# Layer norm and recurrent projection after two convolutions: the low part of W gets a PSUM bank of its own, its sum moves to VectorE

### What is the reference?

```python
# x: (32, 64, 56, 56) float32
x = x + conv_block(group_norm(x))        # conv3x3, bn, relu, conv3x3, bn, + residual, relu
t = tokens(x)                            # (32, 3136, 64)
t = t + attention(layer_norm(t))         # comes down to a constant row of values, per half image
# the part that the change touches:
n  = layer_norm(t)                       # (t - mean) / sqrt(var + 1e-5) over the 64 channels
Wx = n @ W.T
Wx = (Wx - mean(Wx)) * rsqrt(var(Wx) + 1e-5) * gamma + beta   # over all 100352 tokens
y_t = sigmoid(Wx_t + y_{t-1} @ V.T)      # serial, one step per token of an image
x = from_tokens(t + y)
```

### Which lines change?

The low part of W no longer has two matrices `lo_even` and `lo_odd`, accumulated into the two banks over the paired operand, but one, `wc_lo`, whose product with `t_hi` goes to a bank `psL` (formerly `psW`). Centring thus takes three matmuls in place of four. ScalarE copies `psL` to `u_lo`, behind the split of the square, in place of copying u; VectorE adds `u_lo` to the u halves of the banks, behind the reciprocal. The statistics of Wx are taken once an image is complete, over contiguous columns of `wx_t` (the scan's order; the chunks of one image are permuted), except for the last image, where they are taken chunk by chunk as before. In the last turn the store of Wx of the image before the last stands behind the pairing of the last chunk, and the centring of the last chunk stands ahead of the variance of the one before.

```diff
         MATS = 14
         T_LAG, D_LAG, V_LAG, WX_LAG = 1, 2, 3, 4
         ST_LAG = 3
+        BN_LAG = WX_LAG + CPI
         DRAIN = 5
 
         def f32(ap):
...
                         pair_up(it, k)
                         if k % CPI == CPI - 1 and not last:
                             load_x(it * UNROLL + k // CPI + UNROLL, k // CPI)
-                    if began(it, k, ST_LAG) and k - ST_LAG < SLOTS and (k - ST_LAG) % CPI == CPI - 1:
-                        sp.wait_ge(wx_done, g - ST_LAG + 1)
-                        late = k < ST_LAG
-                        store_wx(it - late, (k - ST_LAG) // CPI % UNROLL)
+                    lag = ST_LAG + 1 if last and k == SLOTS - 1 else ST_LAG
+                    if (began(it, k, lag) and k - lag < SLOTS and (k - lag) % CPI == CPI - 1
+                            and not (last and k == SLOTS - 2)):
+                        sp.wait_ge(wx_done, g - lag + 1)
+                        late = k < lag
+                        store_wx(it - late, (k - lag) // CPI % UNROLL)
                     if fetch and k < SLOTS and k % CPI == 1:
                         if isinstance(it, int) and it == TURNS // 2 and k == CPI + 1:
                             for c in range(2):
...
                 need(pe, h_h, g - 1)
                 conv(ps1[k % 2], xn_hi, xn_lo, 0, ODD_START[c], ODD_COUNT[c], 1).then_inc(c1_done, 1)
 
+            def variance(it, k):
+                g = it * SLOTS + k
+                n = (k - V_LAG) % 2
+                pe.wait_ge(sq_l, g - V_LAG + 1)
+                need(pe, sd_done, g - V_LAG)
+                pe.matmul(psV[:, 0:CN], average, sq_lo[:, n, :], start=True, stop=False)
+                pe.matmul(psV[:, 0:CN], average, sq_hi[:, n, :], start=False, stop=True).then_inc(v_done, 1)
+
+            def deviations(it, k):
+                g = it * SLOTS + k
+                n = (k - D_LAG) % 2
+                pe.wait_ge(paired, 64 * (g - D_LAG + 1))
+                need(pe, sq_f_done, g - D_LAG)
+                need(pe, u_done, g - D_LAG)
+                pe.matmul(psE[:, 0:CN], w_even, pair_hl[:, 0, :], start=True, stop=True)
+                pe.matmul(psO[:, 0:CN], w_odd, pair_hl[:, 1, :], start=True, stop=True)
+                pe.matmul(psL[:, 0:CN], wc_lo, t_hi[:, n, :], start=True, stop=True).then_inc(d_done, 1)
+
             def turn(it, last):
                 for k in range(SLOTS + (DRAIN if last else 0)):
                     g, c = it * SLOTS + k, k % CPI
...
                         conv1(it, k + 1)
                     if pair and c == 1:
                         group_mean(*pair)
+                    late_d = last and k == SLOTS + D_LAG - 1
+                    if late_d:
+                        deviations(it, k)
                     if began(it, k, V_LAG) and k - V_LAG < SLOTS:
-                        n = (k - V_LAG) % 2
-                        pe.wait_ge(sq_l, g - V_LAG + 1)
-                        need(pe, sd_done, g - V_LAG)
-                        pe.matmul(psV[:, 0:CN], average, sq_lo[:, n, :], start=True, stop=False)
-                        pe.matmul(psV[:, 0:CN], average, sq_hi[:, n, :], start=False, stop=True).then_inc(v_done, 1)
-                    if began(it, k, D_LAG) and k - D_LAG < SLOTS:
-                        pe.wait_ge(paired, 64 * (g - D_LAG + 1))
-                        need(pe, sq_f_done, g - D_LAG)
-                        need(pe, u_done, g - D_LAG)
-                        pe.matmul(psE[:, 0:CN], lo_even, pair_hl[:, 0, :], start=True, stop=False)
-                        pe.matmul(psE[:, 0:CN], w_even, pair_hl[:, 0, :], start=False, stop=True)
-                        pe.matmul(psO[:, 0:CN], lo_odd, pair_hl[:, 1, :], start=True, stop=False)
-                        pe.matmul(psO[:, 0:CN], w_odd, pair_hl[:, 1, :], start=False, stop=True).then_inc(d_done, 1)
+                        variance(it, k)
+                    if began(it, k, D_LAG) and k - D_LAG < SLOTS and not late_d:
+                        deviations(it, k)
                     if k < SLOTS:
                         pe.wait_ge(h_l, g + 1)
                         need(pe, s_done, g)
...
             for kv in range(HKV):
                 mm = pe.matmul(psV[:, kv:kv + 1], v_sb[0:KEYS, kv, :], probs[0:KEYS, 0:1], start=True, stop=True)
             mm.then_inc(s_att_ps, 1)
-            pe.matmul(psW[:, 0:P], center_f, wt_bd, start=True, stop=True).then_inc(s_wc_ps, 1)
+            pe.matmul(psL[:, 0:P], center_f, wt_bd, start=True, stop=True).then_inc(s_wc_ps, 1)
             group_var(*first_image)
 
             for _ in range(CLOCK_UP):
...
                         act.wait_ge(d_done, g - D_LAG + 1)
                         need(act, sq_l, g - D_LAG - 1)
                         need(act, v_done, g - D_LAG - 1)
-                        need(act, wx_done, g - D_LAG - 1)
                         for half, bank in zip(halves, (psE, psO)):
                             i = act.activation(sq_f[half, n, :], bank[half, 0:CN], ACT.Square)
                         i.then_inc(sq_f_done, 1)
-                        for half, bank in ((halves[1], psE), (halves[0], psO)):
-                            i = act.activation(u_t[half, n, :], bank[half, 0:CN], ACT.Copy)
-                        i.then_inc(u_done, 1)
                         act.wait_ge(sq_f_done, g - D_LAG + 1)
                         act.activation(sq_hi[:, n, :], sq_f[:, n, :], ACT.Copy).then_inc(sq_h, 1)
+                        need(act, u_done, g - D_LAG)
+                        act.activation(u_lo, psL[:, 0:CN], ACT.Copy).then_inc(u_copied, 1)
                     if c == 1 and k < SLOTS and (pair := gn_pair(it, k, last)):
                         group_sd(*pair)
 
...
             for rows in halves:
                 for dst, cen, wc in ((w_even, halves[0], halves[1]), (w_odd, halves[1], halves[0])):
                     dve.tensor_copy(dst[rows, cen], center_f[rows, rows]).then_inc(s_mats, 1)
-                    dve.tensor_copy(dst[rows, wc], psW[rows, rows]).then_inc(s_mats, 1)
-            for dst in (lo_even, lo_odd):
-                dve.memset(f32(dst), 0.0).then_inc(s_mats, 1)
-            dve.wait_ge(s_mats, 12)
-            for rows, cols, hi, dst in ((halves[0], halves[1], w_even, lo_even), (halves[1], halves[0], w_odd, lo_odd)):
-                dve.tensor_tensor(dst[rows, cols], psW[rows, rows], f32(hi)[rows, cols],
+                    dve.tensor_copy(dst[rows, wc], psL[rows, rows]).then_inc(s_mats, 1)
+            for rows in halves:
+                dve.memset(f32(wc_lo)[rows, rows], 0.0).then_inc(s_mats, 1)
+            dve.wait_ge(s_mats, 10)
+            for rows, cols, hi in ((halves[0], halves[1], w_even), (halves[1], halves[0], w_odd)):
+                dve.tensor_tensor(wc_lo[rows, cols], psL[rows, rows], f32(hi)[rows, cols],
                                   ALU.subtract).then_inc(s_mats, 1)
             group_stats(*next_image(0, 0, False))
 
...
                         dve.wait_ge(t_done, g)
                         need(dve, d_done, g - 2)
                         dve.tensor_copy(t_hi[:, n, :], t_t[:, n, :]).then_inc(t_h, 1)
-                    if began(it, k, WX_LAG) and k - WX_LAG < SLOTS:
-                        j = (k - WX_LAG) // CPI
+                    if began(it, k, BN_LAG) and k - BN_LAG < SLOTS - CPI * last:
                         if stats:
                             group_stats(*stats)
                         if pair and c == 0:
                             dve.wait_ge(gn_stats, pair[2] * CPI)
-                        dve.wait_ge(wx_done, g - WX_LAG + 1)
-                        dve.bn_stats(wx_st[:, g - WX_LAG, :], wx_part(j, (k - WX_LAG) % CPI)).then_inc(wxs_done, 1)
-                        if last and k == WX_LAG:
+                        cc, j = (k - BN_LAG) % CPI, (k - BN_LAG) // CPI
+                        dve.wait_ge(wx_done, g - BN_LAG + CPI - cc)
+                        dve.bn_stats(wx_st[:, g - BN_LAG, :], wx_t[:, j % 2, cc * CN:(cc + 1) * CN]).then_inc(wxs_done, 1)
+                        if last and k == BN_LAG:
                             dve.wait_ge(wxs_done, MOST)
                             dve.bn_aggr(wx_most, wx_st.rearrange("p a b -> p (a b)")[:, 0:MOST * 6]).then_inc(most_done, 1)
-                        if last and k == WX_LAG + 1:
+                        if last and k == BN_LAG + 1:
                             dve.wait_ge(most_done, 1)
                             merged = wx_st.rearrange("p a b -> p (a b)")[:, MOST * 6 - 3:MOST * 6]
                             dve.memset(merged[:, 0:1], float(MOST * CN))
...
                             dve.tensor_scalar(merged[:, 2:3], wx_most[:, 1:2], float(MOST * CN), None, ALU.mult).then_inc(most_done, 1)
                     elif stats:
                         group_stats(*stats)
+                    if last and SLOTS - CPI <= k - WX_LAG < SLOTS:
+                        dve.wait_ge(wx_done, g - WX_LAG + 1)
```

(20 more changed lines are left out.)

### What does the profiler show before the change?

One profiled execution on the slowest core, in us unless ns is written; L12 is line 12 of the kernel. 1 busy time (PEld: TensorE's weight loads), 2 busy tenths in 40 slices (PEclk: granted clock), 3 DMA queues, 4 the chain that ended last, 5 costly groups with the idle time before them and its releaser, 6 DMA issues.

```text
span 1232.0 us, 21146 instructions
## 1 busy us (share of the span) xinstructions
PE 1155.1 (94%) x6017; PEld 1090.1 (88%) x6017; DVE 960.0 (78%) x1254; ACT 875.5 (71%) x1825; POOL 759.1 (62%) x690
## 2 busy tenths in 40 slices
PE   5999999999999999999999999999999995999860
PEld 4999999999999999999999999999999994655540
DVE  5487878777877777777777777777778786998768
ACT  3677777777777777777778777777777763776530
POOL 3466666666666666666666666666666651069991
PEclk9999999999999999999999999999999996999985
DMA  9366666666767676768686868686866459639997
GB/s 146 75 126 130 128 128 130 131 131 125 134 125 134 123 135 125 133 128 182 129 184 124 186 126 186 127 184 127 184 130 157 101 115 308 284 136 371 416 391 306
DMA packets 404172, 207.67 MB, mean 169 GB/s; under 512 B 359904, under 2 KB 393600, under 8 KB 402048
## 3 DMA queue, kind: packets, MB, share of 16 engines
q1 hardware_dynamic: 402976, 206.37, 71.4%
q10 hardware_dynamic: 1120, 0.50, 0.2%
HBM read 78.35 MB, written 77.07 MB: 126 GB/s over the span
## 4 chain that ended last, share of the span: by engine, by line
PE 82%; POOL 5%; DVE 4%; ACT 3%; issue 3%; DMA 2%; SPq 1%; ACTq 0%; DVEq 0%; POOLq 0%
PE bank L536 66%; PE bank L619 5%; PE bank L560 2%; PE bank L566 2%; PE bank L567 2%; PE bank L569 2%; PE bank L568 2%; PE bank L561 2%; DVE wxB L1029 1%; POOL wxB L831 1%; POOL wxA L831 1%; DMA wxB<-wx_scratch 1%; ACT wxB L744 1%; POOL extra L831 1%; DMA work<-x 1%
## 5 line engine op out<-in xcount | busy, mean ns | idle before, releaser
L536 PE MATMUL bank<-operands 128*128 128x392 f32 (+2 forms) x4608 | 875.0, 347 | 1.9 <-POOL operands L769 1.9
L536 PEld LDWEIGHTS bank<-operands 128*128 128x128 f32 x4608 | 843.7, 189 | 8.9 <-issue 2.3
L982 DVE RECIPROCAL extra<-extra 128x392 f32<-128x392 f32 x128 | 332.4, 2596 | 170.8 <-ACT extra L705 170.8
L784 POOL TENSOR_TENSOR operands<-extra,operands 128x392 fp32r<-128x392 f32 x128 | 132.5, 1035 | 200.7 <-ACT operands L719 200.7
L683 ACT ACTIVATE work<-bank,extra 64x56 f32<-64x56 f32 (+2 forms) x192 | 110.1, 573 | 191.0 <-PE bank L536 190.2
L784 POOL TENSOR_TENSOR operands<-work,operands 128x392 fp32r<-128x392 f32 x128 | 132.5, 1035 | 112.0 <-DVE operands L954 112.0
L776 POOL TENSOR_TENSOR operands<-work,operands 128x392 fp32r<-128x392 f32 (+1 forms) x128 | 126.6, 989 | 59.3 <-ACT operands L683 59.2
L796 POOL TENSOR_TENSOR work<-extra 128x392 f32<-128x392 f32 x128 | 134.1, 1048 | 8.8 <-DVE extra L982 8.6
L949 DVE SCALAR_TENSOR_TENSOR work<-extra,work 128x392 f32<-128x392 f32 x128 | 120.6, 942 | 13.3 <-DVE extra L942 10.6
L713 ACT ACTIVATE extra<-bank 64x392 f32<-64x392 f32 x256 | 125.6, 491 | 7.1 <-PE bank L569 5.5
L769 POOL TENSOR_TENSOR operands<-work,operands 128x392 fp32r<-128x392 f32 x128 | 120.6, 965 | 12.2 <-ACT operands L667 12.2
(11 more groups left out here) (104 smaller groups left out, 1140.6 us busy)
## 6 DMA issues: line engine op xcount, KB each, us to landing
operands<-operands SPq DMA_DIRECT2D x512, 98.0 KB, 2.2
work<-x SPq DMA_DIRECT2D x64, 392.0 KB, 6.2
t_scratch<-work SPq DMA_DIRECT2D x256, 98.0 KB, 2.8
wx_scratch<-work SPq DMA_DIRECT2D x64, 392.0 KB, 5.8
wxB<-wx_scratch SPq DMA_DIRECT2D x9, 1568.0 KB, 11.4
wxA<-wx_scratch SPq DMA_DIRECT2D x7, 1568.0 KB, 6.8
wxB<-t_scratch SPq DMA_DIRECT2D x14, 784.0 KB, 10.3
wxA<-t_scratch SPq DMA_DIRECT2D x14, 784.0 KB, 7.7
```

The source lines that it names most:

```text
L536: mm = pe.matmul(o[:, a - first:b - first, :], wk[:, n_conv, half, blk, dx, :], src[:, rows, dx:dx + W], start=(n == 0), stop=(n == last))
L784: pool.tensor_tensor(lo[:, n, :], whole[:, n, :], f32(hi[:, n, :]), ALU.subtract).then_inc(signal, 1)
L982: dve.reciprocal(rs_t[:, n, :], sd_t[:, n, :]).then_inc(rs_done, 1)
```

### How fast was the old version?

| what | value |
|---|---|
| median of three runs | 1235.11 us (1233.84 to 1236.05) |
| the profiled execution's own time | 1233.84 us |
| its span in the profile | 1232.0 us |
| mean granted clock of TensorE | 0.972 |
| PE busy | 1155.1 us (94%) |
| DVE busy | 960.0 us (78%) |
| ACT busy | 875.5 us (71%) |
| POOL busy | 759.1 us (62%) |
| chain that ended last | PE 82%, POOL 5%, DVE 4%, ACT 3%, issue 3%, DMA 2% |

### What happened to the run time?

Change in run time: +1.4%.

The changed kernel takes 1251.89 us (1250.43 to 1253.49) against 1234.47 us for the kernel before (four runs, the three above among them): a ratio of 1.0145, 95% interval 1.0132 to 1.0157. It is 17.4 us slower where 20 us faster was forecast. Its profiled execution has a span of 1248.6 us, against 1232.0.

The account below looks back on a forecast made before the run. The prediction took TensorE, busy 62.00 of 62.00 us, to set the pace, with VectorE the risk. 1235.1 - 22.8 (matmuls) + 4 (waits) - 1 (drain) gave 1215.3 us; it predicted 1215 us, range 1208 to 1227.

Parts of the forecast that it names:

- One matmul less per chunk is worth 128 x 0.178 = 22.8 us: On TensorE, never idle: dropping one of 42 matmuls in each of 128 chunks saves 22.8 us.
- The sum costs about 0.57 us per half, and VectorE has room for it on average: On VectorE: sixteen half sums per eight chunks add 9.1 us; 54.5 us plus 2.5 us of waits fits 60.6.
- the direction that was forecast: On VectorE: L949, slowed to 1.3 us while POOL multiplies, moves past that overlap; no resulting time given.
- The late s costs only 0.2 to 0.4 us per two images, some 4 us in all: Where image statistics or coefficients fall in, s comes 1.1 us later, about when conv2 wants it; some 4 us waiting.
- the allowance: Waiting allowed for s coming later behind VectorE's sum: 0.2 to 0.4 us per two images, some 4 us in all.
- About 1 us back in the drain: In the drain u's copies (1.0 us) leave the square-to-split path and the last pairing skips a Wx store: about 1 us.
- The way to slower that was named: Half sums take 1.0 us beside POOL; VectorE needs 63.9 us per eight chunks, ending at 1265 us; slower had chance 0.06.

### Why was the prediction wrong?

The main cause of the slowdown is VectorE's sum of u's high and low part, two halves of 0.564 us between the reciprocal and the next s (s is what VectorE reads out of conv2's bank and makes t from). It makes t late, and TensorE waits at the end of what hangs on t. With the sum alone taken out (ScalarE copies u in its place) and everything else of the change left in, the kernel took 1209.0 us against 1251.9; put alone into the kernel before, it took 1255.3 us against 1235.1. Whether the same 1.1 us in another place of VectorE's queue would be free, no run shows: the attempt, ahead of the reciprocal, used an operation that took 2.0 us.

- **One matmul less per chunk is worth 128 x 0.178 = 22.8 us.** Right. Without the sum sixteen chunks took 121.35 us against 124.14, 0.174 us less per chunk. The whole kernel gained 26.1 us; the 3 us beyond the matmuls were not forecast and were not traced to a cause.
- **The sum costs about 0.57 us per half, and VectorE has room for it on average.** Right: 0.564 us. In 124 us VectorE was busy for 102.03 us. The operation that writes t, which ran beside GpSimd's multiplication before, fell from 942 to 627 ns, the direction that was forecast. But average room did not decide the time here.
- **The late s costs only 0.2 to 0.4 us per two images, some 4 us in all.** This is the step that failed. The forecast looked at two demands on VectorE: conv2, which needs s read out of its bank, and the centring, which needs the sum read out. Conv2's waits for s came to 4.9 us from 50 to 1000 us, about the allowance, and in the whole run one wait for the sum, 0.7 us, shows at the centring's matmul. Not looked at was what hangs on t behind s. From t's high part the way goes through SyncE (store, four pairing DMAs of 0.6 us issue each, 2.1 us from the last issue to landing) to the next centring, and behind the heavy transfers its margin was about half a microsecond before. TensorE then waits four times in sixteen chunks, 3.5 us, and 24.6 us from 50 to 1000 us. A second way goes through GpSimd, whose queue holds the split of t ahead of the next image's low part, and conv1 waits for that: 1.4 us in sixteen chunks, 9.8 us from 50 to 1000 us. All waits there came to 44.2 us, where the kernel before had 0.7, ten times the allowance. That agrees with the times: 22.8 + 17.4 = 40 us lost over the whole kernel, against 22.8 gained.
- **How much of it is the pairing.** With t's low part left out of the pairing (two DMAs fewer, the sum and its delay kept) the kernel took 1228.0 us. That gives back 24 of the 43 us that the sum costs (1251.9 less 1209.0), and TensorE then had no wait for the pairing left in the steady part. It shows that this much passes through the completion of the pairing, not which part of the pairing is to blame.
- **About 1 us back in the drain.** Small and smaller still: from the variance of the fourth last chunk to the first seed of the scan 1039.20 - 1010.08 = 29.1 us before and 1056.50 - 1027.68 = 28.8 after.
- **The way to slower that was named** (half sums of 1.0 us beside GpSimd, 1265 us) was not the way it went: with one input in PSUM they kept 0.564 us.

The range, 1208 to 1227, held only the case in which TensorE's new waits stay below about 16 us in all.

### What carries over to other kernels?

When work is put into the slack of an engine that is not the bottleneck, do not stop at the first consumer of its next result. Follow that result to every wait of the bottleneck, through DMA queues and through the in-order queues of other engines, and read the margin there, at the tightest place of the cycle and not on average. A shorter beat of the bottleneck may take from the same margins: the same 1.1 us cost 20 us in the kernel with 42 matmuls a chunk and 43 us in the one with 41. Those two kernels differ in more than the beat, so this is a likely reading and not a shown one.

### What did the runs show of the hardware?

- A VectorE operation of two SBUF inputs (64x392, float32) averaged 938 ns between 600 and 662 us, where most of them ran beside GpSimd: two of them in a row took 2.05 us there, and 1.13 us where GpSimd was idle for nearly all of that time. With one input in PSUM all 256 in the run took 557 to 572 ns. The Trainium skill, SBUF — State Buffer, section "Who interferes with whom", says that a VectorE instruction with two SBUF inputs contends with a GpSimd instruction that reads SBUF, and that one with at most one SBUF input, outside the two-port performance modes, does not; these runs agree.
- On SyncE's queue the issue behind a load of 2 x 392 KB is held up, whether it is a store of t (2.75 us for two at the place shown, 1.5 elsewhere) or the pairing DMA that was put there instead (2.50 us, where a pairing DMA otherwise takes 0.6). Moving the pairing ahead of the store put this hold onto the transfer that TensorE waits for, and the kernel went from 1251.9 to 1261.3 us.
